# A graph kernel's lookup of sources among sorted destinations: one counting pass in place of two

**Trace summary.** One profiled execution on the slowest core, in us unless ns is written; L12 is line 12 of the kernel. 1 busy time (PEld: TensorE's weight loads), 2 busy tenths in 40 slices (PEclk: granted clock), 3 DMA queues, 4 the chain that ended last, 5 costly groups with the idle time before them and its releaser, 6 DMA issues.

```text
span 1372.4 us, 11941 instructions
## 1 busy us (share of the span) xinstructions
PE 541.0 (39%) x2429; PEld 400.9 (29%) x2429; DVE 809.6 (59%) x2056; ACT 308.6 (22%) x572; POOL 1009.6 (74%) x994
## 2 busy tenths in 40 slices
PE   0276444555455545422231322222221366455410
PEld 0144222333332332321221222222221266455400
DVE  4678556665565557577777774666764465333420
ACT  0133222222222221222222221222221122111100
POOL 4777777777777777277777775777777777777775
PEclk9988777767777777656565555565555555555555
DMA  1100000000000001121221221111110000000000
GB/s 25 48 14 13 19 20 19 20 19 20 19 19 13 19 19 31 37 74 67 74 74 45 74 74 37 61 60 60 60 33 32 4 10 11 11 11 11 11 11 9
DMA packets 43828, 44.16 MB, mean 32 GB/s; under 512 B 26257, under 2 KB 40458, under 8 KB 43786
## 3 DMA queue, kind: packets, MB, share of 16 engines
q1 hardware_dynamic: 12298, 32.89, 6.5%
q0 software_dynamic: 31488, 10.89, 4.8%
HBM read 26.52 MB, written 22.48 MB: 36 GB/s over the span
## 4 chain that ended last, share of the span: by engine, by line
POOL 64%; issue 22%; DMA 4%; DVE 3%; PE 3%; SPq 3%; POOLq 0%; ACT 0%; DVEq 0%; ACTq 0%
POOL x_ring L447 26%; POOL y_ring L447 25%; POOL out_dram L517 13%; DMA brow<-in_L_gnn_b_dram 2%; DMA y_ring<-y_by_slot,si_ring 2%; PE bank L717 1%; SPq L354 1%; PE bank L707 0%; PE bank L588 0%; DVE sc_in L1200 0%; DVE sc_out L1119 0%; SPq L344 0%; SPq L345 0%; DMA y_by_slot<-j_y,j_i 0%; SPq L339 0%
## 5 line engine op out<-in xcount | busy, mean ns | idle before, releaser
L447 POOL DMA_INDIRECT y_ring<-y_by_slot,si_ring x392 | 392.7, 1002 | 123.9 <-issue 123.3
L447 POOL DMA_INDIRECT x_ring<-in_x_dram,si_ring x196 | 210.4, 1073 | 59.7 <-issue 59.4
L447 POOL DMA_INDIRECT x_ring<-in_x_dram,di_ring x196 | 200.9, 1025 | 60.6 <-issue 60.6
L517 POOL DMA_INDIRECT out_dram<-o_ring,di_ring x196 | 200.2, 1022 | 61.1 <-issue 60.5
L1105 DVE TENSOR_SCALAR_CACHE_REDUCE hits<-bank,src 128x196 f32<-128x196 f32 x196 | 82.1, 419 | 167.2 <-PE bank L564 162.8
L671 PE MATMUL bank<-ident,x1d 128*128 128x128 f32 x196 | 43.0, 375 | 271.8 <-DVE x1d L1187 271.8
L671 PEld LDWEIGHTS bank<-ident,x1d 128*128 128x128 f32 x196 | 34.2, 198 | 275.1 <-issue 258.5
L717 PE MATMUL bank<-wf,ZT 128*128 128x32 f32 x392 | 87.9, 392 | 29.7 <-ACT ZT L942 29.7
L717 PEld LDWEIGHTS bank<-wf,ZT 128*128 128x128 f32 x392 | 88.1, 332 | 35.2 <-ACT ZT L942 35.2
L573 PE MATMUL bank<-ident,x_ring 128*128 128x128 f32 x98 | 27.6, 429 | 158.9 <-DMA x_ring<-in_x_dram,si_ring 153.9
L1107 DVE TENSOR_SCALAR_CACHE_REDUCE hits<-bank,src 128x196 f32<-128x196 f32 x196 | 81.9, 418 | 0.2
(11 more groups left out here) (238 smaller groups left out, 1385.2 us busy)
## 6 DMA issues: line engine op xcount, KB each, us to landing
xin<-in_x_dram SPq DMA_DIRECT2D x13, 960.0 KB
out_dram<-od SPq DMA_DIRECT2D x13, 960.0 KB
y_by_slot<-T SPq DMA_DIRECT2D x28, 224.0 KB, 1.9
y_ring<-y_by_slot,si_ring POOLq DMA_INDIRECT x392
x_ring<-in_x_dram,di_ring POOLq DMA_INDIRECT x196, 2.4
x_ring<-in_x_dram,si_ring POOLq DMA_INDIRECT x196, 2.4
out_dram<-o_ring,di_ring POOLq DMA_INDIRECT x196, 2.1
brow<-in_L_gnn_b_dram SPq DMA_DIRECT2D x1, 192.0 KB
```

Of the source, the lines that this page charges most:

```text
L447: nc.gpsimd.indirect_dma_start(out=ring, out_offset=None, in_=table, in_offset=bass.IndirectOffsetOnAxis(ap=idx[:, s, k:k + 1], axis=0), b ...
L517: nc.gpsimd.indirect_dma_start(out=out[:, :], out_offset=bass.IndirectOffsetOnAxis(ap=di_ring[:, s, k:k + 1], axis=0), in_=o_ring[:, s, k, ...
```

**Old kernel.**

| what | value |
|---|---|
| median of 3 runs | 1371.82 us (1371.17 to 1372.31) |
| the profiled execution | 1374.21 us, its span 1372.4 us |
| busy shares | GpSimd 74%, VectorE 59%, TensorE 39%, ScalarE 22% |
| chain that ended last | GpSimd 64%, issue 22%, DMA 4%, VectorE 3%, TensorE 3% |
| gathers of x (L447 into x_ring) | 392, busy 411.3 us, the last issued at 543.8 us |
| stretch 250 to 490 us | GpSimd 186.3 of 240 us busy, VectorE 144.6, TensorE 122.1 |

**Task.**

```python
# layer 0, on x
msg = concatenate([x[dst], x[src] - x[dst]], axis=-1)
h = relu(msg @ W1 + b1); h = relu(h @ W2 + b2); h = relu(h @ W3 + b3)
m = h @ W4 + b4
x = layernorm(x + segment_sum(m, dst) / maximum(count(dst), 1))
# layer 1
deg = segment_sum(edge_weight, dst)
dinv = where(deg > 0, rsqrt(maximum(deg, 1e-12)), 0)
w_hat = -dinv[dst] * edge_weight * dinv[src]
prop = lambda v: segment_sum(w_hat[:, None] * v[src], dst)
Tx1 = prop(x); Tx2 = 2 * prop(Tx1) - x
out = layernorm(x + relu(x @ W[0] + Tx1 @ W[1] + Tx2 @ W[2] + b))
```

**Patch.** The table holds run ends, and one pass sums the place of the match.

The table that TensorE expands now holds dst+1 only at the last edge of each run of equal destinations, and 0 elsewhere. A source then equals at most one entry, and a single operation compares the row with the source, multiplies by the column's place (1 to 196, from a scan of ones) and sums: the sum is the place of the match, or 0 where there is none. The array of the equal counts goes, and the mask is taken from the place. The shifted table for the upper neighbour (last_up) is computed in the same way, ahead of the loop.

```diff
--- before.py
+++ after.py
@@ -98,10 +98,12 @@
         n2dinv = sb("n2dinv", [P, T])
         above = sb("above", [P, T + 4])
         below = sb("below", [P, T])
-        same = sb("same", [P, T])
+        row_up = sb("row_up", [P, T + 1])
+        last_up = sb("last_up", [P, T])
+        place = sb("place", [P, T])
         w_eff = sb("w_eff", [P, T])
         tmp = sb("tmp", [P, T])
-        hits = sb("hits", [P, 4, T])
+        hits = sb("hits", [P, 2, T])
         ones = sb("ones", [P, T])
         epsc = sb("epsc", [P, 1])
         zeros = sb("zeros", [P, T])
@@ -1023,17 +1025,22 @@
             dve.wait_ge(s_edges, 16 * EDGE_DMAS)
             dve.tensor_scalar(dst1[:, :], dst_x[:, :], 1.0, None, ALU.add)
             dve.tensor_scalar(src4[:, 0:T], src_i[:, :], 1.0, 0.25, ALU.add, ALU.mult)
-            link(dve.tensor_scalar(tmp[:, :], dst_up[:, :], 1.0, None, ALU.add))
+            dve.tensor_scalar(row_up[:, 0:T], dst_up[:, :], 1.0, None, ALU.add)
+            dve.tensor_tensor_scan(place[:, :], ones[:, 0:T], ones[:, 0:T], 0.0, ALU.mult, ALU.add)
+            link(dve.tensor_scalar(row_up[:, T:T + 1], dst_x[:, 1:2], 1.0, None, ALU.add))
+            dve.tensor_tensor(last_up[:, :], row_up[:, 0:T], row_up[:, 1:T + 1], ALU.not_equal)
+            link(dve.tensor_tensor(last[:, :], dst1[:, 1:T + 1], dst1[:, 2:T + 2], ALU.not_equal))
+            dve.tensor_tensor(last_up[:, :], last_up[:, :], row_up[:, 0:T], ALU.mult)
+            link(dve.tensor_tensor(d_diff[:, :], last[:, :], dst1[:, 1:T + 1], ALU.mult))
             dve.wait_ge(p_id, 2)
             dve.tensor_copy(ident16[:, :], ident[:, :])
             dve.tensor_scalar(diag[:, :], ident[:, :], dst1[:, 1:2], 0.25, ALU.mult, ALU.mult).then_inc(v_diag, 1)
 
-            link(dve.tensor_tensor(d_diff[:, :], dst1[:, 1:T + 1], tmp[:, :], ALU.subtract))
+            link(dve.tensor_tensor(d_diff[:, :], d_diff[:, :], last_up[:, :], ALU.subtract))
             link(dve.tensor_scalar(d_delta[:, 0, :], d_diff[:, :], 0.25, None, ALU.mult))
             dve.scalar_tensor_tensor(out=d_delta[:, 1, :], in0=d_diff[:, :], scalar=0.25, in1=d_delta[:, 0, :],
                                      op0=ALU.mult, op1=ALU.subtract)
-            dve.tensor_tensor(cont[:, :], dst1[:, 0:T], dst1[:, 1:T + 1], ALU.is_equal)
-            link(dve.tensor_tensor(last[:, :], dst1[:, 1:T + 1], dst1[:, 2:T + 2], ALU.not_equal))
+            link(dve.tensor_tensor(cont[:, :], dst1[:, 0:T], dst1[:, 1:T + 1], ALU.is_equal))
             dve.tensor_tensor_scan(pre[:, :], cont[:, :], zeros[:, :], 1.0, ALU.mult, ALU.add)
             dve.tensor_tensor_scan(cnt[:, :], cont[:, :], ones[:, :], 0.0, ALU.mult, ALU.add)
             link(dve.tensor_tensor_scan(deg[:, :], cont[:, :], w[:, :], 0.0, ALU.mult, ALU.add))
@@ -1102,10 +1109,9 @@
                 need(dve, v_cnt, U)
                 for j in range(2):
                     t = c * C + (2 * u + j)
-                    dve.tensor_scalar(hits[:, 2 * j, :], dq_ps[:, j * T:(j + 1) * T], src4[:, bass.ds(t, 1)], 0.0,
-                                      ALU.is_le, ALU.add, accum_out=below[:, bass.ds(t, 1)])
-                    ins = dve.tensor_scalar(hits[:, 2 * j + 1, :], dq_ps[:, j * T:(j + 1) * T], src4[:, bass.ds(t, 1)], 0.0,
-                                            ALU.is_equal, ALU.add, accum_out=same[:, bass.ds(t, 1)])
+                    ins = dve.scalar_tensor_tensor(out=hits[:, j, :], in0=dq_ps[:, j * T:(j + 1) * T],
+                                                   scalar=src4[:, bass.ds(t, 1)], in1=place[:, :], op0=ALU.is_equal,
+                                                   op1=ALU.mult, accum_out=below[:, bass.ds(t, 1)])
                 ins.then_inc(v_cnt, 1)
 
             def scan(at, c, stage):
@@ -1368,7 +1374,7 @@
             make_y1(LAST - 2, at)
 
             need(dve, v_cnt, 2 * LOOPS * UNITS)
-            at.link(dve.tensor_scalar(tmp[:, :], same[:, :], 0.0, None, ALU.is_gt))
+            at.link(dve.tensor_scalar(tmp[:, :], below[:, :], 0.0, None, ALU.is_gt))
             at.link(dve.scalar_tensor_tensor(out=below[:, :], in0=above[:, 0:T], scalar=float(T), in1=below[:, :],
                                              op0=ALU.mult, op1=ALU.add))
             at.done(dve.tensor_tensor(w_eff[:, :], w[:, :], tmp[:, :], ALU.mult))
```

**Effect.** The edit saved 0.57% of the run time.

The changed kernel takes 1363.62 us (median of 6 runs, 1363.0 to 1364.68) against 1371.49 us (median of 6 runs, 1370.31 to 1372.31): ratio 0.9943, 95% interval 0.9931 to 0.9956. It is faster by 7.9 us. The profiled execution took 1363.5 us with a span of 1361.7 us. The span is 10.7 us shorter than that of before; the profiled execution of before was itself 2.7 us above its median.

A forecast was written before the change was run, and what follows sets the result against it. The prediction took GpSimd's 392 back-to-back gathers of x to set the time up to 544 us. Direct terms on the chain summed to 0; 2 us fewer gather stretches gave 1370 us, range 1362 to 1377.

The forecast's parts named there:

- Counting is off the chain: Stage A, up to 544 us: GpSimd's 392 gathers set the time; about 67 us less VectorE counting adds 0 on the chain.
- The new operation does no harm: Counting loop: the new operation reads a PSUM bank and one SBUF operand, like one that left its gather at 1.00 us.
- The opposite, with 1385 us: Counting loop: the new operation's SBUF operand holds up gathers, 196 passes costing about 0.07 us each; slower outcomes together 0.19.
- Scan and product with rcnt come to miss the gathers: Stage A: both come 0.7 us earlier; scan ends about when the gather needs it, product misses; stretches were 1.77, 1.55 us.
- The size: Whole kernel: a lean of 2 us to less, several us of spread; chances 0.38 faster, 0.43 within 0.2%, 0.19 slower.
- an average over phases: Stage A: by an average phase, the stretches of one chunk's gathers stay at about 1.4 to 1.7 us, as now.

**Why the prediction had the direction and missed the size.**

**The main cause.** The change makes the kernel faster by 7.9 us (1371.5 to 1363.6 us) because the 392 gathers of x, issued back to back by GpSimd, are held up less by VectorE: 10.3 us in place of 19.2 us over 392 x 1.00 us. They are held up less because VectorE's operations with two SBUF operands come at other moments against the gathers once a pass of 0.34 us is missing in each column, and not because VectorE does less. With one such pass put back behind each new one the gathers were held up by 19.4 us and the kernel took 1370.2 us; with two put back, more work than before the change, they were held up by 10.4 us and it took 1365.4 us. With 182 extra passes put where VectorE was idle, the time stayed at 1364.1 us. With the operations with two SBUF operands replaced by ones with a single SBUF operand and a sum (message sums and norms are then not computed), both kernels took the same within 0.9 us (1354.2 and 1355.1 us).

**Counting is off the chain: right.** Between its gathers of x GpSimd waited for its own issue (120.0 us before and 120.3 us after; 0.3 us before for anything else). VectorE's busy time fell by 67 us, as said, and its wait for TensorE's product grew by 51 us in its largest group (162.8 to 213.8 us). Two small readings were off and change nothing: the last counting pass of the kernel before ended at 524.1 us, not 524.4, and the change adds five operations ahead of the loop, not eight.

**The new operation does no harm: right.** It reads a PSUM bank and one SBUF operand. In the trace after, 29 gathers start while it runs with more than 0.26 us to go, 17 of them more than 0.05 us behind its start, and none is over 1.00 us. The opposite, with 1385 us, was the strongest way to be slower and did not come.

**Scan and product with rcnt come to miss the gathers: right, and this is the gain.** It was said that what follows a unit comes 0.7 us earlier, and that the scan would then end just about when a gather needs it. Scan and product stretched gathers by 11.0 us before and by 1.6 us after. All other operations together: 8.2 and 8.7 us.

**The size: wrong, by the step from there to the sum.** The prediction found the phase of the two costliest operations in the rows, and then let it go for an average over phases, 1.4 to 1.7 us a chunk "as now", with 2 us of gain; it held a change within 0.2% for likelier (0.43) than a gain (0.38). What failed is that no average phase comes about. The loop repeats one phase, so that what is read for one chunk holds for many: before, the scan stretched 11 gathers in the 14 chunks, most of them by 0.77 us, and the product 7, most of them by 0.55 us; after, the scan stretched 7 by more than 0.02 us, six of them by less than 0.4 us, and the product none. The term of scan and product was 9.4 us, and the kernel before less this term would be 1362.4 us. The 2 us that were forecast came from no count, so that the size has no support in the prediction. An average can be estimated from the traces: an operation of length L holds up only a gather that starts while it runs, and by its remaining time less 0.20 us (scan), 0.17 us (product) or 0.13 us (the others). At random phase it then costs the square of L less that figure, over 2 x 1.3 us: 0.35 for the scan, 0.20 for the product, 0.09 for each of six of 0.62 us, 1.1 us a chunk. For 14 chunks, with the one dense centring (1.9 us before, 1.3 after) and about 1 us ahead of the loop, this is about 18 us by estimate. The kernel before, at 19.2 us, lies near it, and the changed one, at 10.3 us, far below it: the change met a favourable phase, and only a reading of the phase could have told so.

**How the collision works.** In the kernel before, these rows stand within 1.5 us (timeline: start, duration, what):

```profile
270.61 1.00 POOL L447 DMA_INDIRECT x_ring<-in_x_dram,si_ring  x1 [0.30 <-issue]
...
270.62 0.90 DVE L1283 TENSOR_TENSOR corr<-sc_out,rcnt 128x448 f32<-128x448 f32 x1
271.67 0.63 DVE L1285 TENSOR_TENSOR corr<-X,corr 128x448 f32<-128x448 f32 x1
271.92 1.25 POOL L447 DMA_INDIRECT x_ring<-in_x_dram,di_ring  x1 [0.30 <-issue]
```

The product starts 0.01 us behind a gather, covers most of it, and the gather is not longer. The residual starts 0.25 us ahead of the next gather, and that one ends 0.87 us after the residual. In all such cases of the two kernels the gather ended 0.79 to 0.88 us after the VectorE operation: a gather that comes second waits for the operation's end. The other way round there is next to no waiting. The product above takes 0.90 us beside a running gather, as it does elsewhere, and operations of 0.62 us keep their length in the same place. Only where both start nearly together is VectorE drawn out, by up to 0.07 us, as this scan (1.16 us elsewhere), and the gather is then not longer although it started 0.04 us later:

```profile
97.28 1.23 DVE L1119 TENSOR_TENSOR_SCAN sc_out<-mk,sc_in 128x480 f32<-128x480 f32 x1
97.32 1.00 POOL L447 DMA_INDIRECT x_ring<-in_x_dram,si_ring  x1 [0.30 <-issue]
```

In the Trainium skill, "SBUF — State Buffer", section "SBUF: two separate sides", the port pair that VectorE and GpSimd share is an exclusive lock: whichever starts first, a VectorE operation in a 2-port perf mode or with two SBUF inputs (these only against a GpSimd operation that reads SBUF) or a GpSimd operation, has it for the whole instruction, and the other fully blocks. The traces agree with this where VectorE is first. In the two kernels, before and after, 79 gathers started inside an operation with two SBUF operands that had more than 0.26 us to go. 71 were stretched, and the 8 others had started within 0.04 us of the operation's start. 138 started so inside a reduction, a counting pass or another operation with one SBUF operand or with PSUM, and one was stretched. The traces do not agree where the gather is first: VectorE was not blocked for the length of a gather, as the product of 0.90 us above shows, and the measurement decides.

The one exception matters for the reading "two SBUF operands". It is a cast from SBUF to SBUF ahead of the loop, with one operand and no sum:

```profile
65.73 0.42 DVE L1146 CAST b_parts<-brow 1x512 bf16<-1x512 f32 x1
65.82 1.20 POOL L447 DMA_INDIRECT x_ring<-in_x_dram,si_ring  x1 [0.30 <-issue]
```

Five more gathers ahead of the loop, with 0.24 us or less to go, were stretched by 0.04 to 0.12 us in the same way by casts and plain tensor_scalar operations from SBUF to SBUF. So a single SBUF operand does not by itself make an operation harmless; the replacements that were harmless, of up to 0.91 us, all wrote a sum besides.

**What stays open.** With the second pass put back the kernel took 1370.2 us, 1.9 us less than the kernel before beside it, though its gathers took as long (411.4 us). Of the 1.7 us between the spans of the two traces, 1.3 us lie in the stage of the later gathers of y1 and y2 (392 gathers of 392.7 us before, 391.3 us with the pass back). In the seven traces this group takes 391.3 to 392.7 us with no order by the edit, so that chance is possible and a cause in the other small operations of the changed prologue is not excluded; no run separates them. Why a plain cast holds up a gather and an operation with a sum does not was not tested either.

**What to carry to other kernels.**

Where GpSimd issues DMAs back to back and sets the time, the cost of VectorE is not its busy time but the number and the length of its operations with two SBUF operands, and their phase: look at the mean of one gather against its median before anything else. A change that moves such operations by a fraction of the gathers' period moves the time, either way, and that gain is a matter of phase that the next edit can take back: against the kernel before beside each, one extra pass a column took back 0.41% of the time (5.6 us) and two extra passes took back nothing that stands out of the spread (0.02%). What does not hang on the phase is to have fewer or shorter operations of this kind. With none in stage A the kernel was 17.9 us faster, more than twice what the change gave; this is a bound, since those kernels leave out sums and norms that are needed.

**What the runs showed of the hardware.**

Time is not monotonic in the work of an engine off the chain: with 0, 1 and 2 extra passes of 0.34 us behind each counting pass the kernel took 1363.6, 1370.2 and 1365.4 us (0.9943, 0.9984 and 0.9941 of the kernel before beside each). And a gather that starts just ahead of a VectorE operation with two SBUF operands, or up to 0.04 us behind its start, is not slowed by it at all, while one that started 0.13 us behind the start of a scan took 1.84 us: some hundredths of a microsecond between two starts decide over up to 0.8 us. VectorE, in turn, loses at most 0.07 us to a gather.
